# A DLRM tower with a two-layer CIN: the second layer's product over 256 columns, once per superblock

### Which function is being tuned?

```python
e = jnp.stack([tbl_f[ids[:, f]] for f in range(39)], axis=1)        # 2048 x 39 x 16
def cin(X0, weights):
    Xi, res = X0, []
    for W in weights:                                                # W0: 39*39 x 128, W1: 39*128 x 128
        z = jnp.einsum('bmd,bnd->bdmn', X0, Xi).reshape(B, 16, -1)
        Xi = jnp.einsum('bdp,po->bod', z, W)
        res.append(Xi)
    return jnp.sum(jnp.concatenate(res, axis=1), axis=-1)            # 2048 x 256
h = jnp.concatenate([cin(e, [W0, W1]), dense_ctx], axis=1)           # 2048 x 272
h = relu(h @ W_top1 + b_top1); h = relu(h @ W_top2 + b_top2)
y = h @ W_top3
```

### Which lines change?

The two tiles of a superblock share one product: `cin2_ps` is 256 columns wide, and each field's matmul takes both tiles' moments. The 39 fields are dealt out, seven at a time, behind groups 3 to 6 of chunk 8 (which is the next superblock's chunk 0) and groups 0 and 1 of its chunk 1. ScalarE copies the result and the first layer's sums once per superblock. The last superblock keeps the product by tile.

```diff
@@ -72,8 +72,11 @@
 TOP_AT = {(4, 1): 0, (4, 4): 1, (CHUNKS, 1): 2, (CHUNKS, 5): 3}
 TOP_AT_LAST = {(4, 1): 0, (4, 4): 1, (6, 1): 2, (6, 5): 3}
 TURNS_AT = 3
-CIN2_AT = 1
-CIN2_STEP = -(-FIELDS // (GROUPS * (TILE_CHUNKS - 1) - CIN2_AT))
+CIN2_AT = 3
+CIN2_SLOTS = 6
+CIN2_STEP = -(-FIELDS // CIN2_SLOTS)
+CIN2_LAST_AT = 1
+CIN2_LAST_STEP = -(-FIELDS // (GROUPS * (TILE_CHUNKS - 1) - CIN2_LAST_AT))
 LOOKED = (21, 23, 25, 27)
 LOOKS, LOOK_STEP = len(LOOKED), 2
 LOW = 8
@@ -172,7 +175,7 @@
             "p (a c) -> p a c", a=PARTS)
 
         cin1_ps = [ctx.enter_context(nc.psum_tensor(f"cin1_ps{i}", [P, SUBS * OUT], F32)) for i in range(2)]
-        cin2_ps = ctx.enter_context(nc.psum_tensor("cin2_ps", [OUT, TILE], F32))
+        cin2_ps = ctx.enter_context(nc.psum_tensor("cin2_ps", [OUT, SUPER], F32))
         mom_ps = ctx.enter_context(nc.psum_tensor("mom_ps", [P, MOM_ROUNDS, HALVES, 512], F32))
         turn_bank = ctx.enter_context(nc.psum_tensor("turn_bank", [P, 512], F32))
         top_ps = turn_bank[:, :].rearrange("p (j b) -> p j b", j=2)
@@ -408,16 +411,23 @@
                 at_least(act, mom_sum, HALVES * MOM_ROUNDS * TILE_CHUNKS * tile)
                 nc.scalar.mul(diag[:, :, i, 0:FIELDS], x0t[:, :, :], mask_sb[:, i:i + 1]).then_inc(diag_done, 1)
 
-            def store_sums(s, t):
-
-
-                act.wait_ge(mom_done, MOM_ROUNDS * TILE_CHUNKS * (2 * s + t + 1))
+            def store_sums(s):
+
+                act.wait_ge(mom_done, MOM_ROUNDS * CHUNKS * (s + 1))
+                nc.scalar.copy(res_sb[:, 0, :].rearrange("p (t b) -> p t b", t=2), moments[:, :, FIELDS, :]).then_inc(res_done, 1)
+
+            def store_cin2(s):
+
+                act.wait_ge(cin2_sum, s + 1)
+                nc.scalar.copy(res_sb[:, 1, :], cin2_ps[:, :]).then_inc(res_done, 1)
+
+            def store_last(t):
+
+                end = N_SUPER - 1
+                act.wait_ge(mom_done, MOM_ROUNDS * TILE_CHUNKS * (2 * end + t + 1))
                 nc.scalar.copy(res_sb[:, 0, t * TILE:(t + 1) * TILE], moments[:, t, FIELDS, :]).then_inc(res_done, 1)
-
-            def store_cin2(s, t):
-
-                act.wait_ge(cin2_sum, 2 * s + t + 1)
-                nc.scalar.copy(res_sb[:, 1, t * TILE:(t + 1) * TILE], cin2_ps[:, :]).then_inc(res_done, 1)
+                act.wait_ge(cin2_sum, end + t + 1)
+                nc.scalar.copy(res_sb[:, 1, t * TILE:(t + 1) * TILE], cin2_ps[:, :TILE]).then_inc(res_done, 1)
 
             def hidden1(s, half, sums):
                 act.wait_ge(hid1_sum, 2 * s + half + 1)
@@ -463,6 +473,8 @@
                                 write_rows(2 * s_t + t)
                         if k % TILE_CHUNKS == 3 and g == READ_AT and not (is_last(s) and k >= TILE_CHUNKS):
                             read_rows(2 * s_t + t)
+                        if k == 1 and g == MOMENTS_AT and not first:
+                            store_cin2(s - 1)
                         if g == MOMENTS_AT and before:
                             for r in range(MOM_ROUNDS):
                                 store_moments(c - 1, k1, r)
@@ -472,12 +484,10 @@
                             fill_diagonal(2 * s + k // TILE_CHUNKS, g - DIAGONAL_AT)
                         if top_step(s, k, g) is not None:
                             TOP_STEPS[top_step(s, k, g)](s - 1)
-                    if k == TILE_CHUNKS - 1 and not first:
-                        store_sums(s - 1, 1)
-                        store_cin2(s - 1, 1)
-                    if k == 2 * TILE_CHUNKS - 1:
-                        store_sums(s, 0)
-                        store_cin2(s, 0)
+                    if k == CHUNKS:
+                        store_sums(s)
+                    if k == CHUNKS - 1 and is_last(s):
+                        store_last(0)
 
 
             act.wait_ge(look_loaded, 48)
@@ -504,8 +514,7 @@
             store_x1(c, CHUNKS - 1)
             for r in range(MOM_ROUNDS):
                 store_moments(c, CHUNKS - 1, r)
-            store_sums(N_SUPER - 1, 1)
-            store_cin2(N_SUPER - 1, 1)
+            store_last(1)
             hidden1(N_SUPER - 1, 0, end_hidden1[:2])
             hidden1(N_SUPER - 1, 1, end_hidden1[2:])
             hidden2(N_SUPER - 1, end_hidden2)
@@ -640,14 +649,27 @@
                             if i == MOM_SUBS - 1:
                                 last.then_inc(mom_sum, 1)
 
-            def cin2(s, t, fields):
+            def cin2(s, fields):
 
                 for m in fields:
                     if m == 0:
 
-                        pe.wait_ge(mom_done, MOM_ROUNDS * TILE_CHUNKS * (2 * s + t + 1))
-                        at_least(pe, res_done, 2 * (2 * s + t))
-                    last = mm(cin2_ps[:, :], w1_sb[:, m, :], moments[:, t, m, :], start=(m == 0), stop=(m == FIELDS - 1))
+                        pe.wait_ge(mom_done, MOM_ROUNDS * CHUNKS * (s + 1))
+                        at_least(pe, res_done, 2 * s)
+                    last = mm(cin2_ps[:, :].rearrange("p (t b) -> p t b", t=2), w1_sb[:, m, :], moments[:, :, m, :],
+                              start=(m == 0), stop=(m == FIELDS - 1))
+                    if m == FIELDS - 1:
+                        last.then_inc(cin2_sum, 1)
+
+            def cin2_last(t, fields):
+
+                end = N_SUPER - 1
+                for m in fields:
+                    if m == 0:
+
+                        pe.wait_ge(mom_done, MOM_ROUNDS * TILE_CHUNKS * (2 * end + t + 1))
+                        pe.wait_ge(res_done, 2 * (end + t))
+                    last = mm(cin2_ps[:, :TILE], w1_sb[:, m, :], moments[:, t, m, :], start=(m == 0), stop=(m == FIELDS - 1))
                     if m == FIELDS - 1:
                         last.then_inc(cin2_sum, 1)
 
@@ -655,7 +677,7 @@
                 if half:
                     pe.wait_ge(hid1_done, 4 * s + 2)
                 else:
-                    pe.wait_ge(res_done, 4 * (s + 1))
+                    pe.wait_ge(res_done, 2 * (s + 1))
 
                     at_least(pe, y_done, s)
                 for j in range(2):
@@ -721,13 +743,12 @@
                             look(2 * s + k // TILE_CHUNKS + 1)
                         if g == MOMENTS_AT and before:
                             sum_moments(c - 1, (k - 1) % CHUNKS, 2 * s + (k - 1) // TILE_CHUNKS)
-                        slot = (k % TILE_CHUNKS - 1) * GROUPS + g - CIN2_AT
-                        if slot >= 0 and not (first and k < TILE_CHUNKS):
-                            fields = range(slot * CIN2_STEP, min(FIELDS, (slot + 1) * CIN2_STEP))
-                            if k < TILE_CHUNKS:
-                                cin2(s - 1, 1, fields)
-                            else:
-                                cin2(s, 0, fields)
+                        slot = (k - CHUNKS) % CHUNKS * GROUPS + g - CIN2_AT
+                        if k in (1, CHUNKS) and 0 <= slot < CIN2_SLOTS and not (first and k == 1):
+                            cin2(s if k == CHUNKS else s - 1, range(slot * CIN2_STEP, min(FIELDS, (slot + 1) * CIN2_STEP)))
+                        slot = (k % TILE_CHUNKS - 1) * GROUPS + g - CIN2_LAST_AT
+                        if is_last(s) and k > TILE_CHUNKS and slot >= 0:
+                            cin2_last(0, range(slot * CIN2_LAST_STEP, min(FIELDS, (slot + 1) * CIN2_LAST_STEP)))
                         if top_step(s, k, g) is not None:
                             TOP_STEPS[top_step(s, k, g)](s - 1)
                 if not is_last(s):
@@ -746,10 +767,10 @@
             for o in range(HID1 // P):
                 mm(end_hidden1[o], dense_sb[:, BATCH + o * P:BATCH + (o + 1) * P],
                    dense_sb[:, end * SUPER:BATCH], start=True, stop=False)
-            cin2(end, 1, range(FIELDS))
+            cin2_last(1, range(FIELDS))
             for i in range(2):
 
-                pe.wait_ge(res_done, 4 * end + 3 + i)
+                pe.wait_ge(res_done, 2 * end + 3 + i)
                 for o in range(HID1 // P):
                     last = mm(end_hidden1[o], top1a_sb[:, i, o * P:(o + 1) * P], res_sb[:, i, :],
                               start=False, stop=(i == 1))
```

### Where does the old version spend its time?

The page is one execution under the profiler, slowest core; times in us unless marked ns, Lnnn a source line. Parts: engine busy times, 40 slices in busy tenths (PEclk is TensorE's granted clock), DMA queues, the critical chain, the costliest instruction groups (busy, mean ns, idle before and its releaser), DMA issues.

```text
span 845.1 us, 17094 instructions
## 1 busy us (share of the span) xinstructions
PE 758.6 (90%) x6560; PEld 721.5 (85%) x6560; DVE 349.6 (41%) x502; ACT 304.9 (36%) x491; POOL 560.1 (66%) x564
## 2 busy tenths in 40 slices
PE   0017588998999999999999999999999999999998
PEld 0017578997999999999999999999999999999987
DVE  2105335363544444454545444454545354444320
ACT  2122322334444434253443444342534434443222
POOL 6777777777777777777777777777777777500000
PEclk9999789999999999999999999999999999999999
DMA  8325353635454554537354545445363545433200
GB/s 249 66 28 127 82 89 106 109 105 83 117 92 118 95 111 110 96 99 106 100 91 118 85 121 95 110 108 94 103 102 99 88 121 89 120 78 103 81 1 1
DMA packets 125393, 82.29 MB, mean 97 GB/s; under 512 B 85674, under 2 KB 94898, under 8 KB 125172
## 3 DMA queue, kind: packets, MB, share of 16 engines
q1 hardware_dynamic: 41348, 66.39, 26.7%
q10 hardware_dynamic: 66048, 10.23, 10.7%
q0 software_dynamic: 17920, 4.62, 8.6%
HBM read 19.15 MB, written 5.12 MB: 29 GB/s over the span
## 4 chain that ended last, share of the span: by engine, by line
PE 76%; POOL 17%; issue 5%; DMA 1%; ACT 1%; DVE 0%; ACTq 0%
PE cin_ps L623 40%; POOL emb L339 17%; PE cin_ps L650 16%; PE mom_ps L638 8%; PE turn_bank L664 3%; PE turn_bank L673 3%; PE turn_bank L601 3%; PE turn_bank L609 1%; PE turn_bank L680 1%; PE mom_ps L762 0%; DMA ids_sb<-in_ids 0%; PE turn_bank L665 0%; DMA emb<-in_tbl,ids_sb 0%; ACT moments L400 0%; PE cin_ps L754 0%
## 5 line engine op out<-in xcount | busy, mean ns | idle before, releaser
L339 POOL DMA_INDIRECT emb<-in_tbl,ids_sb x560 | 559.9, 1000 | 174.0 <-issue 170.4
L623 PE MATMUL cin_ps<-w_sb,pairs 117*128 117x128 f32 (+1 forms) x3584 | 466.4, 278 | 13.4 <-DVE pairs L530 13.4
L623 PEld LDWEIGHTS cin_ps<-w_sb,pairs 117*128 117x128 f32 (+1 forms) x3584 | 435.0, 194 | 22.1 <-issue 13.9
L530 DVE TENSOR_TENSOR pairs<-cols,slots 117x512 f32<-117x512 f32 (+1 forms) x256 | 177.1, 692 | 334.0 <-PE cin_ps L623 254.4
L650 PE MATMUL cin_ps<-moments,w_sb 128*128 128x128 f32 x1248 | 193.6, 279 | 0.0
L530 DVE TENSOR_TENSOR pairs<-slots 117x512 f32<-117x512 f32 x192 | 133.6, 697 | 109.6 <-PE cin_ps L623 105.2
L650 PEld LDWEIGHTS cin_ps<-moments,w_sb 128*128 128x128 f32 x1248 | 163.7, 191 | 7.9 <-issue 7.9
L400 ACT COPY moments<-mom_ps 128x640 f32<-128x640 f32 x128 | 82.3, 695 | 165.4 <-PE mom_ps L638 161.4
L638 PE MATMUL mom_ps<-diag,x_sb 64*128 64x160 f32 x1024 | 87.4, 310 | 6.5 <-ACT x_sb L394 6.5
L364 ACT COPY rows<-emb 128x468 f32<-128x468 f32 x64 | 60.6, 1001 | 74.6 <-DMA emb<-in_tbl,ids_sb 74.6
L601 PE MATMUL turn_bank<-ident_sb,rows 128*117 128x128 f32 x244 | 39.5, 287 | 52.6 <-ACT rows L364 49.7
(11 more groups left out here) (49 smaller groups left out, 159.6 us busy)
## 6 DMA issues: line engine op xcount, KB each, us to landing
slots<-cols SPq DMA_DIRECT2D x704, 78.0 KB
emb<-in_tbl,ids_sb POOLq DMA_INDIRECT x560
turned_rows<-rows ACTq DMA_DIRECT2D x16, 312.0 KB
x0t<-turned_rows ACTq DMA_DIRECT2D x16, 312.0 KB
wide_ids<-in_looked_ids SPq DMA_DIRECT2D x16, 256.0 KB, 3.6
w_sb<-in_w SPq DMA_DIRECT2D x1, 2496.0 KB, 16.5
moments<-in_pair_w SPq DMA_DIRECT2D x1, 819.0 KB
top1a_sb<-in_w_top1a SPq DMA_DIRECT2D x1, 512.0 KB, 15.7
```

The costliest lines, as they stand in the source:

```text
L339: pool.indirect_dma_start(out=emb[:, s % 2, t, f * DIM:(f + 1) * DIM], out_offset=None, in_=tables[f], in_offset=bass.IndirectOffsetOnAxis ...
L530: nc.vector.tensor_tensor(pairs[:r, nk % PAIR_BUFS, :], slot[a][:r], slot[b][:r], ALU.mult).then_inc(pairs_done, 1)
L623: last = mm(cin1_ps[k % 2][:, j * OUT:(j + 1) * OUT], pairs[:r, (GROUPS * k + g) % PAIR_BUFS, j * P:(j + 1) * P], w0_sb[:r, g, :], start=( ...
```

### How fast was the old version?

| | |
|---|---|
| time, median of 3 runs | 847.96 us (847.25 to 849.99) |
| the profiled execution: its own time, its span | 846.92 us, 845.1 us |
| TensorE matmuls (PE) | 758.6 us busy, 90%, x6560 |
| TensorE weight loads (PEld) | 721.5 us, 85%, x6560 |
| VectorE (DVE) | 349.6 us, 41% |
| ScalarE (ACT) | 304.9 us, 36% |
| GpSimd (POOL) | 560.1 us, 66% |
| granted TensorE clock, mean | 0.987 |
| L650, the second layer's product | 1248 instructions, 128 columns each |

### What did the forecast say?

TensorE was taken to bound the kernel from 200 us on. Gain at most 2.7 - 3.6 + 3.1 = 2.2 us, less 0.1 us seven times, left about 1.5: 846.5 us, range 843.8 to 850.8.

### Did it help?

Slower: a run takes 3.3% more time than it did.

The changed kernel takes 877.3 us (868.2 to 877.8, 6 runs) against 847.2 us (846.3 to 850.0, 6 runs): the ratio over all runs is 1.033, with a 95% interval of 1.029 to 1.038 (the medians alone give 1.036). By the medians it is 30 us slower, far outside the range of the prediction. Five of its six runs lie between 876.3 and 877.8 us, one at 868.2. The profiled execution took 877.75 us, its span is 875.9 us.

The account below looks back on a forecast made before the run.

Parts of the forecast that it names:

- TensorE's work falls by 3.7 us: Joined product on TensorE: 256-column instructions save 0.013 us per field, 0.52 us per superblock, 3.7 us over seven.
- The gathers cap the gain: First quarter, up to tile 4's rows at 237.4 us: TensorE waits for gathers, so gain at most 2.2 us.
- the 3.6 us foreseen: At tile 4's rows: 16 fields of product still to do that the old kernel had done, 3.6 us.
- 2.7 us less was assumed: Up to tile 4's rows: the old kernel had 2.7 us to spare, counted as gain.
- The product waits 0.1 us for the last moments: Product starts one group behind the last moments: a wait for their copy, estimated 0.1 us, seven times.
- The strongest way to slower: Half from chunk 2 to 6 shrinks to 37.8 us; SyncE's 44 copies need 35; if late, about 856; slower 0.24.

### Why was the prediction wrong?

It forecast 846.5 us and no change that counts; the kernel takes 877.3, against 847.2 before. The main cause is the place of the product, not its width. With the product at its old 128 columns but in the six new places the kernel took 882.6 us; with 256 columns in the old places it took 844.0. In the places that it left, the product had given two other chains of work their time: the DMA copies into the slots (the rotated columns that VectorE multiplies), and ScalarE's copies out of the one PSUM bank of the turns (TensorE's transposes of a tile's rows).

- *TensorE's work falls by 3.7 us.* Right in kind and nearly in size. A 256-column instruction took 0.216 us as forecast, and the width alone saved 3.1 us. The sum itself was a little off: 8.71/78 and 3.46/16 us give 0.014 us per field, 0.55 per superblock and 3.9 in all, not 0.013, 0.52 and 3.7.
- *The gathers cap the gain: tile 4's rows come at 237.4 us, and 2.2 us at most is left.* The mechanism was there, but the arrival was taken as fixed. The rows came at 241.6 us, and the work left at that point was larger by the 3.6 us foreseen. The start up to tile 4's turn was 2.6 us longer where 2.7 us less was assumed. The end, behind the last full superblock, was 9.9 us longer, 3.1 us of it this deferred work (the 3.6 us less the 0.5 that the wide product saves). Another 1.3 us there is the last 78 matmuls, which took 10.2 us where they took 8.9 before. TensorE's granted clock fell to 0.50, the 1.2 GHz level, from 855 to 857 us, behind idle gaps of 0.8 and 1.0 us; behind the same two gaps the old kernel's stayed at 1.00, 2.4 GHz. No run shows why.
- *The product waits 0.1 us for the last moments.* Harmless, as said: no such wait shows among TensorE's.
- *The strongest way to slower: eleven slot copies a chunk against a lean half of 37.8 us, "they just fit", about 856 if late by 0.7 us per half.* This is the step that failed: the sum held the lateness at nothing. The comparison was of rates over the half only: 44 copies take 36.8 us, and the half measured 39.3, so in rate they do fit. But a tile's copies cannot start before its last columns are there, and only one chunk lies between them and the first use. A chunk lasted 10.9 us with two fields of the product behind each of its groups (463.8 to 474.6 us in the old kernel, from moments to moments) and lasts 7.7 with nothing but its groups and moments (487.3 to 495.1 us in the changed one). The eleven copies of the new tile's first chunk need 9.2 us at 0.84 us each: less than the one, more than the other. From 200 us on VectorE waited 73.5 us for slots, where it had waited 3.8. In the long half the queue stood idle for 12 us, as its two buffers were full, so the halves do not balance. With four copies a chunk in place of eleven the changed kernel took 861.5 us, 15.8 us less, and VectorE's waits for slots behind 200 us were gone; the same cut on the kernel before changed nothing (847.9). So the cost was named as a risk, but at 0.7 us in each of 14 halves, 9.8 us, where it was 15.8, 1.1 us a half.
- *Missing altogether: the turns.* Four turns share one PSUM bank, and 0.44 us of product between them gave ScalarE the time to empty it. Without it TensorE waits 14 times, 12.1 us in all against 3.0. Copying the first quarter's columns ahead of the second moments took the changed kernel to 872.2 us, 5.1 less, which is within the scatter of its runs; with four slot copies a chunk the same order took it from 861.5 to 856.1 us, 5.4 less, which is not.

So of the 30.1 us, 15.8 are late slots (up to 1.3 of them may be the clock's, which did not fall at the end of the trace with four copies) and 5.4 the order of copies at the turns. The 8.9 us left are read from the trace of the kernel with four slot copies and the earlier copy of the columns at once, not taken away by a run. It starts 2.5 us later up to tile 4's turn, takes 0.4 us more per superblock than the kernel before where 0.5 less was forecast, and ends 4.9 us later, 3.1 us of it deferred work; the other 1.8 us there have no cause shown. What share of the late slots is the queue's serial issue, and what is the landing of the copies, stays open: at one turn the chain of waits held 4.1 us of starting five copies and 4.4 us until the fifth was there, and cutting the copies takes away both. The Trainium skill says, in "DMA: Bandwidth & Descriptors", section "Issuing engines are not separate DMA queues", that starting DMAs from several engines saves only the time their sequencers need to start them. Here that time is what the queue's row shows, 36.8 us for 44 copies back to back; no run here moved copies to a second queue.

### What carries over to other kernels?

Work that is spread between the steps of a pipeline is also its spacing: before gathering it into one place, read off every chain that crosses the emptied places (last columns, copies, first use; turn, copy out, next turn) and compare its latency with the shorter distance, not only its rate with the longer stretch. Compare the rate over the shortest stretch too: 44 copies fitted into their 39.3 us, but the first eleven, at 9.2 us, did not fit into the 7.7 us of a bare chunk. Where half of a loop gets shorter and half longer, look at how far a queue can run ahead: this one, with two buffers, stood idle for 12 us in the long half and could not lend them to the short one. And two effects of one change, here width and place, are worth a run each: one was worth 3.1 us, the other cost 35.

### What did the runs show that was not expected?

The gathers, which the change does not touch, ran slower on average in every kernel with the product in the new places: 1020 to 1029 ns in the five traces, against 997 to 1005 ns in the three with the product in the old ones. From 60 us on the median is 944 to 947 ns in every trace, so it is some of the gathers that take longer. Over 560 gathers that is some 12 us of GpSimd's time. The first copy of tile 4's rows began between 239.8 and 241.6 us in the five, and between 235.4 and 237.5 in the three. The average stayed high with 64% fewer slot copies (1020 ns), so the number of these copies does not explain it; what does was not tried.

With less to do before tile 2's rows, TensorE waits there for 7.5 us where it waited 3.3; its granted clock from 150 to 160 us was 0.77 on average against 0.93 (behind the wait it stood at 0.50, the 1.2 GHz level, up to 154 us, and at 1.00, 2.4 GHz, from 156 us on). The 16 moment matmuls behind the wait took 2.51 us against 1.84, and 1.36 at full clock.
